# One more dense section, one fetched group less, and sixteen keys chosen from one row of sums

### What is the reference?

```python
def _pk(x, Wq_pk, pk_keys):                     # per token and head: 16 of 64*64 rows
    q = (x @ Wq_pk).reshape(b, n, P, HEADS, DIM_KEY).transpose(2, 0, 1, 3, 4)
    sim = jnp.einsum('pbnhd,pkhd->pbnhk', q, pk_keys)          # two rows of 64 scores
    scores, idx = jax.lax.top_k(sim, PK_TOPK)                  # 16 best of each
    score = scores[0][..., :, None] + scores[1][..., None, :]  # 16 x 16 sums
    index = idx[0][..., :, None] + (idx[1] * NUM_KEYS)[..., None, :]
    final_scores, pk_idx = jax.lax.top_k(score, FINAL_TOPK)    # 16 best sums
    return softmax(final_scores), take_along_axis(index, pk_idx)
...
k = jnp.einsum('bnhk,bnhkd->bnhd', kv_scores, keys_table[ind])
v = jnp.einsum('bnhk,bnhkd->bnhd', kv_scores, values_table[ind])
sim = jnp.einsum('bihd,bjhd->bhij', q, k)       # then causal softmax attention, 8 heads
```

### Which lines change?

1. `memory`: head 7's last third of tokens becomes a dense section. Eighteen dense sections and six fetched groups.
2. `memory`: the selection no longer takes the second eight of each 64 scores. The eight best of each side are found; the candidates are one row of 158 sums: 64 of one side with the other's best, 64 the other way round (its eight best dropped out), and 30 inner pairs. The sixteen best sums come from that row, where 54 candidates stood. In the fetched groups, matching an index to its row number is done for three tiles at once over 30 entries instead of 54, and the rest of the indices is arithmetic.
3. `front`: the last stage's products of the first third of the tokens come before the experts end; the vector engine casts fewer expert outputs; the order of the last norms is changed, and the adds `residual` come later.

```diff
-CAND = [(0, 1, 16), (1, 1, 8), (2, 2, 5), (4, 4, 3), (8, 8, 1)]
-NCAND = sum(n * m for _, n, m in CAND)
+BEST = 8
+INNER = [(0, 2, 7), (2, 2, 4), (4, 4, 2)]
+NINNER = sum(n * m for _, n, m in INNER)
+NROW = 2 * NK + NINNER
...
         def by_vector(k):
-            return k % 3 == 2
+            return k % 3 == 2 and k < NE
...
-        AFTER_TOKENS, AFTER_RETENTION, BEFORE_GATES, AFTER_EXPERTS, BEFORE_LAST_HEADS, AFTER_PROJ = 22, 20, 12, 14, 6, 16
+        AFTER_TOKENS, AFTER_RETENTION, BEFORE_GATES, AFTER_EXPERTS, BEFORE_LAST_HEADS, AFTER_PROJ = 22, 20, 12, 24, 4, 16
...
+                if n == FIRST_HEADS_AT:
+                    pe.wait_ge(s_hid, UNITS)
+                    heads_in(0)
+            pe.wait_ge(s_gated, UNITS)
+            heads_in(1)
             turn_y(NU - 1)
             fill(AFTER_EXPERTS)
...
-            squares(0)
-            root(7, st[:, 0, last], st[:, 1, last])
             squares(1)
-            head_root(8, 0)
-            root(9, st[:, 0, last], st[:, 1, last])
-            head_root(10, 1)
-            copy_normed(NORM3, xT, psA, (2,))
-            squares(2)
-            head_root(11, 2)
+            head_root(7, 0)
+            root(8, st[:, 0, last], st[:, 1, last])
+            head_root(9, 1)
+            root(10, st[:, 0, last], st[:, 1, last])
+            copy_normed(NORM3, xT, psA[:, 2:3, :], (NU - 1,))
+            squares(NU - 1)
+            head_root(11, NU - 1)
...
             head_sums(NU - 1)
-            for u in range(NU):
-                residual(u)
-            c(head_norm(NU - 1, 11))
+            c(head_norm(NU - 1))
...
+            residual(0)
             dve.wait_ge(s_kvs_ps, 1)
             v.tensor_tensor(kvs[:, :], psC[0:D, 0, 0:D], headmean[:, :], ALU.mult).then_inc(s_kvs, 1)
+            residual(1)
...
-FETCHED_HEADS, LAST_FETCHED = 2, 1
-FETCHED = [(h, c) for h in range(FETCHED_HEADS) for c in range(NU)] + [(H - 1, c) for c in range(NU - LAST_FETCHED, NU)]
+FETCHED_HEADS = 2
+FETCHED = [(h, c) for h in range(FETCHED_HEADS) for c in range(NU)]
...
-PIECES = {0: ("max0",), 1: ("max1",), 2: ("drop0",), 3: ("drop1",), 4: ("next0",), 5: ("next1",), 6: ("shift",), 7: ("sums",),
+PIECES = {0: ("max0",), 2: ("max1",), 5: ("shift",), 6: ("drop",), 7: ("inner",),
...
-                    for w in range(2):
-                        top = t16[:, :, w, 0:1]
-                        ch.send(v.tensor_tensor(tr[:, :, w, :], t16[:, :, w, :], top.to_broadcast([P, 3, TOPK]), ALU.subtract))
-                        ch.send(v.tensor_tensor(ab[:, w, :, :], sc[:, 3 * c:3 * c + 3, w, h, :], top.to_broadcast([P, 3, NK]), ALU.subtract))
+                    ch.send(v.tensor_tensor(tr[:, :, :, :], t8[:, :, :, :], t8[:, :, :, 0:1].to_broadcast([P, 3, 2, BEST]), ALU.subtract))
+                    for w, to in ((0, row[:, :, 0:NK]), (1, ab[:, 1, :, :])):
+                        ch.send(v.tensor_tensor(to, sc[:, 3 * c:3 * c + 3, w, h, :], t8[:, :, w, 0:1].to_broadcast([P, 3, NK]), ALU.subtract))
+                elif what == "drop":
+                    for ti in range(3):
+                        ch.send(v.match_replace(row[:, ti, NK:2 * NK], tr[:, ti, 1, :], ab[:, 1, ti, :], -3.0e38))
+                elif what == "inner":
+                    inner_pairs(ch, row[:, :, 2 * NK:], tr)
...
                 elif what == "match":
+                    wide = [P, 3, NINNER, TOPK]
+                    fch.send(v.tensor_tensor(f_match[:, :, :, :], number[:, :, :].unsqueeze(1).to_broadcast(wide),
+                                             f_c_no[:, :, :].unsqueeze(2).to_broadcast(wide), ALU.is_equal))
+                elif what == "hit":
+                    wide = [P, 3, NINNER, TOPK]
+                    fch.send(v.tensor_tensor(f_match[:, :, :, :], f_match[:, :, :, :], f_inner[:, :, :].unsqueeze(3).to_broadcast(wide), ALU.mult))
+                elif what == "half":
+                    half_of = NINNER // 2
+                    fch.send(v.tensor_tensor(f_match[:, :, 0:half_of, :], f_match[:, :, 0:half_of, :], f_match[:, :, half_of:, :], ALU.add))
+                elif what == "inner_key":
+                    fch.send(v.tensor_reduce(f_picked[:, :, :], f_match[:, :, 0:NINNER // 2, :].rearrange("p t n k -> p t k n"), AX_X, ALU.add))
+                elif what == "first":
...
```

More of the change, by code:

```diff
@@ L75, in constants @@
     c["headmean"] = np.where(hd[:, None] == hd[None, :], 1.0 / SEQ, 0.0).astype(np.float32)
-    c["number"] = np.tile(np.arange(NCAND, dtype=np.float16)[:, None], (P, 1, TOPK))
+    c["number"] = np.tile(np.arange(2 * NK, NROW, dtype=np.float16)[:, None], (P, 1, TOPK))
     c["causal"] = np.where(n > m, NEG, 0.0).astype(np.float32)
@@ L443, in _, with heads_in @@
             mm.then_inc(s_lg_ps, 1)
+            def heads_in(u):
+                need_xT(NORM3, u)
+                for ti in range(3):
+                    mm = pe.matmul(kv3[u][:, ti * 2 * D:(ti + 1) * 2 * D], xT1[:, u, cols_of(ti)], wkv3[:, :], start=True, stop=True)
+                mm.then_inc(s_kv3_ps, 1)
+                if u == NU - 1:
+                    pe.wait_ge(s_q3, 1)
+                pe.matmul(q3[u], wq3[:, :], xT[:, u, :], start=True, stop=True).then_inc(s_q3_ps, 1)
             def turn_y(u):
@@ L507, in _ @@
                     turn_normed(NORM3, None, psB[:, 2:3, :], (u,))
+                if n == FIRST_HEADS_AT:
[3 more added lines that the diff above has]
+            heads_in(1)
             turn_y(NU - 1)
             fill(AFTER_EXPERTS)
-            for u in range(NU):
[L512 to L521, removed]
+            turn_normed(NORM3, None, psA[:, 2:3, :], (NU - 1,))
+            heads_in(NU - 1)
             for i in range(NI):
@@ L573, in _, with squares, head_root @@
             roots = 2
+            def squares(u):
+                act.wait_ge(s_kv3_ps, u + 1)
+                act.activation(kq[:, 3 * u:3 * u + 3, :], kv3[u].rearrange("p (i n) -> p i n", i=3), ACT.Square).then_inc(s_sq, 1)
+                act.wait_ge(s_q3_ps, u + 1)
+                act.activation(q3T[:, u, :], q3[u], ACT.Identity, bias=bq3[:, 0:1]).then_inc(s_q3, 1)
+            def head_root(n, u):
+                groups = slice(u * 3 * NG, (u + 1) * 3 * NG)
+                root(n, gs[:, 0, groups], gs[:, 1, groups], 1.0 / (HC - 1))
             def sums_out(u):
@@ L602, in _ @@
                     sums_out(YT_AT[n])
+                if n == FIRST_HEADS_AT + 1:
+                    squares(0)
                 if n in LAST_ROOTS:
@@ L818, in residual @@
                 c.send(v.tensor_tensor(h2[:, tiles, :], h2[:, tiles, :], xn[:, tiles, :], ALU.add))
+            head_sums(0)
             last_norm(NU - 1, "stats")
             last_norm(NU - 1, "spread")
-            head_sums(0)
+            head_sums(1)
             last_norm(NU - 1, "norm")
@@ L827, in _ @@
             last_norm(NU - 1, "spread2")
-            head_sums(1)
             last_norm(NU - 1, "norm2")
             for u in range(NU - 1):
-                head_norm(u, (8, 10)[u]).then_inc(s_kvm, 1)
+                head_norm(u).then_inc(s_kvm, 1)
             head_sums(NU - 1)
-            for u in range(NU):
-                residual(u)
-            c(head_norm(NU - 1, 11))
+            c(head_norm(NU - 1))
             last = kv[:, 3 * NU - 3:, :]
@@ L843, in _ @@
                 v.tensor_tensor(xT[:, u, :], xT[:, u, :], psB[0:D, u, 0:C3], ALU.add).then_inc(s_ret3, 1)
+            residual(NU - 1)
             ge = vs
@@ L851, in _ @@
             norm(h2[:, :, :], xn[:, :, :], 12, s_xn, x2, False)
-FETCHED_HEADS, LAST_FETCHED = 2, 1
-FETCHED = [(h, c) for h in range(FETCHED_HEADS) for c in range(NU)] + [(H - 1, c) for c in range(NU - LAST_FETCHED, NU)]
-DENSE = [(h, c) for h in range(FETCHED_HEADS, H) for c in range(NU) if (h, c) not in FETCHED]
-SECTIONS, H_DENSE, ROW_HEADS = len(DENSE), H - FETCHED_HEADS, FETCHED_HEADS + 1
+FETCHED_HEADS = 2
+FETCHED = [(h, c) for h in range(FETCHED_HEADS) for c in range(NU)]
+DENSE = [(h, c) for h in range(FETCHED_HEADS, H) for c in range(NU)]
+SECTIONS, H_DENSE, ROW_HEADS = len(DENSE), H - FETCHED_HEADS, FETCHED_HEADS
 NP = KT // 2
-PIECES = {0: ("max0",), 1: ("max1",), 2: ("drop0",), 3: ("drop1",), 4: ("next0",), 5: ("next1",), 6: ("shift",), 7: ("sums",),
+PIECES = {0: ("max0",), 2: ("max1",), 5: ("shift",), 6: ("drop",), 7: ("inner",),
           8: ("smax",), 9: ("sdrop",), 10: ("snext",), 11: ("bound",), 12: ("parts",), 14: ("scale",), 15: ("low",)}
-SECOND_PIECES = {0: ('shift', 'sums'), 1: ('smax', 'sdrop', 'snext'), 2: ('bound', 'parts'), 3: ('scale',), 4: ('low',)}
+SECOND_PIECES = {0: ('shift', 'drop', 'inner'), 1: ('smax', 'sdrop', 'snext'), 2: ('bound', 'parts'), 3: ('scale',), 4: ('low',)}
 SECOND_ROOTS_AT, SECOND_LOW_AT, FIRST_TURNS = 3, 5, 4
@@ L885 @@
 HELD = {"turn": 2, "result": 2, "keys": 1, "pairs": 1}
-FETCH_PARTS = [(what, half) for what in ("max", "drop", "next", "where", "where_next") for half in range(2)]
```

(95 more changed lines are left out.)

54 lines of the change are left out of this document (16 added, 38 removed).

### What did one profiled run look like?

How to read it: one execution, slowest core, us unless ns; L and a number is a source line. 1 busy time by engine, 2 the same in 40 slices (tenths; PEclk the granted TensorE clock), 3 DMA queues, 4 the chain that set the end, 5 groups by cost and what they waited for, 6 DMA issues and landing times. The chain is left out here.

```text
span 972.4 us, 15367 instructions; the slowest of 8 cores (931.7 to 972.4 us)
## 1 busy us (share of the span) xinstructions
PE 842.1 (87%) x4649; PEld 602.9 (62%) x4649; DVE 740.2 (76%) x2694; ACT 513.5 (53%) x1277; POOL 407.8 (42%) x443
## 2 busy tenths in 40 slices
PE   6699867787878799989999899999998868888886
PEld 3468734554555566656666566666766557777776
DVE  1667867699997797987998799896744358877885
ACT  1328623654534355645545455545654467777775
POOL 7417721000464565665665565565663011111110
PEclk9789997899999899998999999999998979999999
DMA  9600000002112211131113111311111000000000
GB/s 209 182 1 2 1 1 0 1 1 88 33 44 98 66 39 42 43 126 33 42 41 130 38 39 42 125 44 36 44 44 28 1 13 2 1 1 1 1 1 12
DMA packets 14772, 41.25 MB, mean 42 GB/s; under 512 B 7180, under 2 KB 7342, under 8 KB 13796
## 3 DMA queue, kind: packets, MB, share of 16 engines
q0 software_dynamic: 11168, 22.35, 9.0%
q1 hardware_dynamic: 3524, 17.93, 5.9%
HBM read 39.99 MB, written 0.26 MB: 41 GB/s over the span
## 5 line engine op out<-in xcount | busy, mean ns | idle before, releaser
L1095 POOL DMA_INDIRECT memory_sb_fetched<-in_rows_dram,memory_sb_f_index x301 | 294.6, 979 | 301.4 <-PE memory_psKV L1189 116.3
L1215 PE MATMUL memory_psKV<-memory_sb_ww,kept_sb_table 128*128 128x342 f32 x1088 | 419.7, 476 | 0.0
L1554 DVE SCALAR_TENSOR_TENSOR memory_sb_ww<-memory_psS,memory_sb_ww 128x684 f32<-128x684 f32 x272 | 234.0, 861 | 72.6 <-ACT memory_sb_ww L1326 64.6
L1326 ACT ACTIVATE memory_sb_ww<-memory_psS 128x684 f32<-128x684 f32 x272 | 201.5, 749 | 157.5 <-PE memory_psS L1149 111.1
L1215 PEld LDWEIGHTS memory_psKV<-memory_sb_ww,kept_sb_table 128*128 128x128 f32 x1088 | 180.7, 194 | 19.8
L1149 PE MATMUL memory_psS<-memory_sb_stack,kept_sb_sel 128*128 128x342 f16 x544 | 125.9, 314 | 25.3 <-DVE memory_sb_ww L1554 23.0
L1189 PEld LDWEIGHTS memory_psKV<-memory_sb_f_w,memory_sb_fetched 128*128 128x128 f32 x602 | 107.3, 194 | 49.5 <-issue 3.2
L1149 PEld LDWEIGHTS memory_psS<-memory_sb_stack,kept_sb_sel 128*128 128x128 f16 x544 | 48.0, 100 | 91.8 <-DVE memory_sb_ww L1554 42.5
L1849 DVE TENSOR_TENSOR attn_sb_ex_lo<-attn_psB,attn_sb_ex_hi 114x342 fp32r<-114x342 f32 x144 | 63.3, 452 | 26.7 <-ACT attn_sb_ex_hi L1828 24.4
L1189 PE MATMUL memory_psKV<-memory_sb_f_w,memory_sb_fetched 128*128 128x8 f32 x602 | 83.4, 225 | 0.0
L1828 ACT CAST attn_sb_ex_hi<-attn_psB 114x342 fp32r<-114x342 f32 x144 | 58.1, 408 | 45.0 <-PE attn_psB L1769 43.7
(11 more groups left out here) (326 smaller groups left out, 1443.3 us busy)
## 6 DMA issues: line engine op xcount, KB each, us to landing
kept_sb_table<-in_table_dram SPq DMA_DIRECT2D x6, 2048.0 KB
memory_sb_fetched<-in_rows_dram,memory_sb_f_index POOLq DMA_INDIRECT x301
front_sb_xt<-in_x_dram SPq DMA_DIRECT2D x4, 544.0 KB, 13.6
kept_sb_table<-in_w_dram SPq DMA_DIRECT2D x2, 512.0 KB, 18.2
front_sb_wsp<-in_L_tok_W_dram SPq DMA_DIRECT2D x1, 630.0 KB
front_sb_hid_apart<-in_w_dram POOLq DMA_DIRECT2D x1, 512.0 KB, 14.6
kept_sb_table<-in_wq_dram SPq DMA_DIRECT2D x2, 256.0 KB, 22.9
kept_sb_pkeys<-in_pkeys_dram POOLq DMA_DIRECT2D x1, 512.0 KB, 21.2
```

The costliest lines, as they stand in the source:

```text
L1095: v.indirect_dma_start(fetched[:, n % RING, :], None, t["rows"], bass.IndirectOffsetOnAxis(f_index[:, g % 2, b:b + 1], 0)).then_inc(s_fetc ...
L1215: mm = pe.matmul(psKV[:, 0:C3], tab[:, h % 2, kt, :], ww[:, m % WW, k, :], start=False, stop=(kt == KT - 1))
L1326: act.activation(ww[:, m % WW, :, :], bank(m), ACT.Exp).then_inc(s_exp, 1)
L1554: v.scalar_tensor_tensor(ww[:, m % WW, :, :], bank(m), -SHIFT, ww[:, m % WW, :, :], ALU.is_ge, ALU.mult).then_inc(s_weight, 1)
```

### How long did it take before?

| | |
|---|---|
| time, median of 3 | 982.96 us (981.11 to 991.93) |
| profiled execution: time, span of its slowest core | 974.16 us, 972.4 us |
| spans of cores 0 to 3, 4 to 7 | 931.7 to 938.2 us, 952.9 to 972.4 us |
| mean granted TensorE clock, cores 0 to 3, 4 to 7 (median) | 0.962, 0.960 |
| busy: PE, DVE, ACT, POOL | 842.1, 740.2, 513.5, 407.8 us |
| `front` ends, first matmul of `memory` | 168.3 us |
| PE busy between 260 and 740 us | 439 us of 480 |
| longest waits of PE and its weight loads there for DVE (L1149 for L1554) | 23.4 us (loads), 9.3 us (matmuls) |
| the three adds `residual` (L818), one after another at 149.29 us | 2.26 us |
| square root for the last head norm after them (ACT L548) | 150.07 to 150.34 us |
| its first reader on DVE (L809) | 151.48 us |

### Did it help?

| | before | after |
|---|---|---|
| time, median | 982.04 us (980.92 to 991.93, 4 runs) | 936.68 us (933.93 to 937.71, 4 runs) |
| profiled execution: time, span of its slowest core | 974.16, 972.4 us | 936.84, 935.0 us |
| busy on the slowest core: PE, DVE, ACT, POOL | 842.1, 740.2, 513.5, 407.8 us | 842.4, 705.1, 533.7, 364.7 us |

A forecast was written before the change was run, and what follows sets the result against it. The memory stage was taken as held by PE and VectorE at once, PE being 92% busy. Section +20, idle time back -20, ahead of first unit -3, front -4: 7 us less than 983, so 976 us, range 960 to 994.

The forecast's parts named there:

- one dense section more for one fetched group less: Memory stage: a dense section costs 32.1 us of busy PE, a fetched group returns 11.9; PE gains 20 us, on the path.
- PE idles some 48 us in the stage, about half of it behind VectorE's mask: Memory stage: of PE's 48 us idle, about 20 us expected back, most of it before 280 us.
- The forecast was -7 us: Whole kernel: 20 - 20 - 3 - 4 sums to 7 us less than 983 us.
- VectorE's relief: Memory stage: VectorE has less work and PE waits less behind its mask, about 20 us back.
- What comes ahead of the loop: Ahead of the first unit: shorter first selections save about 3 us more.
- the front: Front: later adds save 1.1 us, other reordering and casts moved off VectorE perhaps 3 us; 4 us in the sum.
- VectorE's relief in busy time: Memory stage: VectorE ends about 33 us lower in busy time and no longer equals PE.
- The strongest case for the other side: Memory stage: PE's waits are its own order and bank handoffs; 10 us more, 993 us; slower by over 1% given 0.16.

### Why was the prediction right on four cores and wrong for the time?

The time fell by 45 us, from 982.04 to 936.68 us, where 6 us were forecast. **The main cause is the pace of the row fetches.** The change spreads 258 indirect DMAs over 257 units of the loop where 301 were spread over 241: one per 1.00 unit instead of one per 0.80. From the first fetch to the last that is one per 1.80 us (core 4 after, 237.3 to 699.3 us) instead of one per 1.54 us (core 0 before, 247.4 to 710.1 us), and far fewer start within 1.35 us of the one before: 36 of 257 instead of 151 to 156 of 300 on the undisturbed cores. At the old pace, on one of the two dies, what TensorE finishes reaches the other engines microseconds late, again and again, and the whole core stands. With the changed kernel's fetches put back to the old pace, and the selections that feed them with them, the time was 973.96 us. With every seventh fetch of the kernel before left out, and all else in place, it was 947.57 us; with all left out it was 939.72 us, and the dies were level.

Point by point:

- **The step that failed: one dense section more for one fetched group less, "PE has 20 us more ... That lies on the path".** The group was priced at its busy TensorE time, 11.9 us, and its fetches' effect on the rest of the core at nothing, without a reason. With the new selection and front in both, seven groups took 965.38 us and six took 936.68 us: 29 us less, where 20 us more were forecast. (On an undisturbed core the step did cost: 522.9 to 538.3 us in the loop, 15.4 us.) On the late die the seventh group, with the pace that it forced, cost far more than its products. No row of busy time shows such a price: it is time in which the whole core stands.
- **The same error in the idle time: "PE idles some 48 us in the stage, about half of it behind VectorE's mask".** The waits for the mask are much the same on both dies (of PE, from 168 to 780 us: 23.0 us on core 4, 22.8 us on core 0). The other half was left unexplained. From 280 to 680 us PE was idle 33.6 us on core 4 and 11.2 us on core 0, with the same program (the two stretches stand below); the 22.4 us between them are the lag. The spans had said it: medians of 936.4 and 970.0 us, at clocks of 0.962 and 0.960. That gap was taken as given. The stage was also read as ending at about 750 us; on core 4 its last product starts at 772.8 us.
- **The undisturbed core was forecast to 2 us, in part by luck.** The forecast was -7 us; on the die that isn't late the median span went from 936.4 to 927.2 us, -9. The section less a group was put at +20 us and cost 15.4 us in the loop; VectorE's relief was put at -20 us and gave 15.8 us (538.7 to 522.9 us at seventeen sections and seven groups). These two misses cancel. What comes ahead of the loop (first matmul of the memory stage to the first product, median of eight cores) was put at -3 us and went from 22.8 to 21.4 us; the front (first matmul of the memory stage, median of eight) at -4 us and went from 172.6 to 165.7 us, -7.
- **VectorE's relief in busy time was sized right.** It was said to end 33 us lower; it went from 740.2 to 705.1 us, -35.
- **The strongest case for the other side** (a late core's waits being TensorE's own order, 993 us) saw that part of the waits weren't VectorE's, but took them to be fixed.

The two stretches of the kernel before (length, busy us and count of each engine, clock, DMA share, GB/s):

```profile
core 0: us, PE busy (x) PEld busy (x) DVE busy (x) ACT busy (x) POOL busy (x), PEclk, DMA share, GB/s
280.00:680.00 400.00, 388.77 (x2100) 272.31 (x2100) 365.65 (x1470) 222.98 (x490) 259.52 (x263) 1.00 0.23 65
...
core 4: us, PE busy (x) PEld busy (x) DVE busy (x) ACT busy (x) POOL busy (x), PEclk, DMA share, GB/s
280.00:680.00 400.00, 366.37 (x1913) 253.14 (x1911) 339.79 (x1379) 201.56 (x452) 234.28 (x239) 0.97 0.21 61
```

VectorE, too, was less busy on the core that was late (339.79 against 365.65 us): it wasn't what held it.

A late update costs twice. On core 4 before, TensorE stood still for 5.4 us from 330.3 us on, and the granted clock of 330 to 340 us was 0.61 (1.00 on core 0), so part of that time ran at 1.2 GHz instead of 2.4: two products of the table took 1.35 us at 336.86 us, and 0.74 us at 328.73 us.

What is not shown is which part of a fetch does it: the transfers of 128 rows, the 0.94 us instruction with which GpSimd starts each, or the semaphore writes at the end. The Trainium skill ("DMA: Bandwidth & Descriptors", section on why a DMA increments its semaphore by 16 and not by 1) says that each participating DMA engine writes its own increment. No run here separates those writes from the data. Nor is it shown why only one die is late, and why almost only TensorE's updates are. The number of VectorE's increments was ruled out: 516 fewer changed the time by 0.3% (interval -0.3% to +0.8%).

Another rule of the Trainium skill ("NOTIFIC — the notification-queue block", section 7.1, on overflow) is that the path of the trace records can hold up an engine when a queue in it is full. If the number of instruction records did it here, the lag would follow that number, and it doesn't. On the slowest core the profile counts 15,377 instructions with the fetches left out, without a lag; 15,680 in the changed kernel with 864 increments added on SyncE, with late loops of 542.6 to 551.9 us; and 14,813 in the changed kernel at the old pace, with late loops of 561.8 to 589.6 us. So the trace speaks against records of instructions as the cause, and leaves those of transfers open.

### What carries over to other kernels?

Look at the spans of all cores before the rows of the slowest one, and read the same stretch on a core of the faster die beside it: what differs is not the cost of the work. Where many small indirect DMAs run beside a tight loop of semaphores, their pace is a parameter to try by itself; here a quarter more distance between them was worth 37 us with the work unchanged. An experiment that changes how much is fetched should hold that pace fixed, or it measures two things.

### What did the runs show of the hardware?

- With the row fetches left out, the loop took 538.3 to 538.4 us on all eight cores. With them, in the kernel before, one die took 21 to 42 us more. In all 13 runs of the kernel before on one chip it was the same four cores, and in all 7 on another chip the other four.
- Late updates of TensorE (in the loop, over 1 us behind the end of the product) were recorded on one die alone, and only from the first row fetch until 1.5 us after the start of the last. Their number goes with the number of fetches that start less than 1.35 us after the one before (counted on the undisturbed cores):

| kernel | distances under 1.35 us | late updates on a late core |
|---|---|---|
| before | 151 to 156 of 300 | 79 to 113 |
| changed, fetches at the old pace | 157 to 168 of 257 | 76 to 103 |
| before, every seventh fetch left out | 92 to 95 of 259 | 16 to 43 |
| changed | 36 of 257 | 13 to 22 |
| before, no fetches | none | none |

- The lag is steep in the pace: from one fetch per 0.80 unit to one per 0.93 (the mean with every seventh left out) the extra of the late loops fell from 21 to 42 us to 4 to 16 us.
- Nothing to speak of waited for the data: the loop without any fetch took 538.3 us, one with all of them 538.9 us at most on the undisturbed die.
- A search of VectorE over 158 numbers took 0.31 us and one over 64 took 0.21 us, so one search over 158 cost less than two over 64.
